# Prologue and end of a recurrent layer: first norm in the feed-forward's tail, first sums on VectorE, biases by products, unread products in waits

**Profiler page.** One profiled execution on the slowest core, in us unless ns is written; L12 is line 12 of the kernel. 1 busy time (PEld: TensorE's weight loads), 2 busy tenths in 40 slices (PEclk: granted clock), 3 DMA queues, 4 the chain that ended last, 5 costly groups with the idle time before them and its releaser, 6 DMA issues. The chain is left out here.

```text
span 4079.9 us, 71207 instructions
## 1 busy us (share of the span) xinstructions
PE 3690.2 (90%) x21637; PEld 2818.7 (69%) x21637; DVE 2953.4 (72%) x6718; ACT 2035.7 (50%) x5168; POOL 1846.5 (45%) x1265
## 2 busy tenths in 40 slices
PE   7999999899999978999999678999999999999976
PEld 6777777777777757999999555666565566656643
DVE  6778777888888866556655357777778777777773
ACT  5777777777777755455555312333333333333321
POOL 5444444644444430000000146666666666666662
PEclk9999999999999989999999788999999999999988
DMA  5344444544444432010001200000000000000000
GB/s 149 98 108 112 98 103 109 144 124 110 116 122 122 126 98 76 31 46 31 31 31 46 103 14 19 24 25 24 25 24 25 24 25 24 25 24 24 19 19 16
DMA packets 144450, 256.58 MB, mean 63 GB/s; under 512 B 25024, under 2 KB 29888, under 8 KB 143264
## 3 DMA queue, kind: packets, MB, share of 16 engines
q1 hardware_dynamic: 144288, 254.50, 22.9%
HBM read 107.61 MB, written 33.55 MB: 35 GB/s over the span
## 5 line engine op out<-in xcount | busy, mean ns | idle before, releaser
L434 POOL TENSOR_TENSOR a_prob<-a_prob,a_rsums 128x512 f32<-128x512 f32 x512 | 539.5, 1055 | 781.9 <-DVE a_rsums L612 781.8
L1374 POOL TENSOR_TENSOR c_S<-c_S,c_rT 128x1024 f32<-128x1024 f32 x256 | 603.6, 2358 | 323.6 <-DVE c_S L1693 323.6
L506 ACT ACTIVATE a_prob<-a_t,a_tmin 128x256 f32<-128x256 f32 x1024 | 512.6, 501 | 367.3 <-DVE a_tmin L605 366.1
L1693 DVE TENSOR_TENSOR_SCAN c_S<-c_wT,c_vb 128x512 f32<-128x512 f32 x512 | 625.1, 1221 | 44.6 <-issue 2.7
L1688 DVE TENSOR_TENSOR c_vb<-c_kT,c_vb 128x510 f32<-128x510 f32 x512 | 351.3, 686 | 294.1 <-PE c_vb L1884 271.6
L601 DVE SCALAR_TENSOR_TENSOR a_ps_s<-a_ps_s,a_mask 128x512 f32<-128x512 f32 x512 | 357.4, 698 | 180.7 <-PE a_ps_s L702 112.5
L605 DVE CUSTOM_DVE_ANT_0 a_t<-a_ps_s,a_mneg 128x256 f32<-128x256 f32 x1024 | 394.2, 422 | 60.1 <-issue 0.7
L712 PE MATMUL a_ps_t<-w_ident,a_prob 128*128 128x128 f32 x2048 | 323.5, 282 | 27.3 <-ACT a_probT L516 18.0
L1884 PE MATMUL c_vb<-c_vhl,c_spread 128*128 128x512 f32 x512 | 296.2, 588 | 45.7 <-DVE c_S L1693 33.2
L976 PE MATMUL b_ps<-b_ln_high,b_w_high 128*128 128x256 f32 x1024 | 290.9, 284 | 17.6 <-DVE b_ln_low L918 17.6
L702 PE MATMUL a_ps_s<-a_stack 96*128 96x256 f32 x1024 | 230.3, 307 | 82.4 <-DMA a_stack<-a_parts_qk 65.3
(11 more groups left out here) (232 smaller groups left out, 9582.6 us busy)
## 6 DMA issues: line engine op xcount, KB each, us to landing
a_stack<-a_parts_qk SPq DMA_DIRECT2D x768, 128.0 KB, 2.4
w_x_in<-x SPq DMA_DIRECT2D x48, 512.0 KB, 3.9
x<-a_xb SPq DMA_DIRECT2D x32, 512.0 KB, 2.8
w_x_in<-in_x SPq DMA_DIRECT2D x16, 512.0 KB, 3.6
a_xb<-in_x SPq DMA_DIRECT2D x16, 512.0 KB, 3.6
a_enc<-in_ctx SPq DMA_DIRECT2D x16, 512.0 KB, 4.4
a_xb<-x SPq DMA_DIRECT2D x16, 512.0 KB, 3.6
b_shared<-in_w SPq DMA_DIRECT2D x16, 512.0 KB, 4.6
```

The lines of the kernel that those rows point to most:

```text
L434: nc.gpsimd.tensor_tensor(prob[:, h % 4, :, :], prob[:, h % 4, :, :], rsums[:, h, :].unsqueeze(2).to_broadcast([P, TC, T]), ALU.mult).then ...
L506: op = nc.scalar.activation(prob[:, n % 4, tc, :], t[:, n % 2, tc, :], ACT.Exp, bias=tmin[:, n, tc:tc + 1], scale=-1.0, accum_out=psums[:, ...
L1374: nc.gpsimd.tensor_tensor(S[:, n % 4, :, :], S[:, n % 4, :, :], rT[:, par, :, :], ALU.mult).then_inc(z_ready, 1)
L1693: nc.vector.tensor_tensor_scan(flat(pair(S[:, n % 4, :, :], i)), flat(pair(wT[:, par, :, :], i)), flat(x), 0.0, ALU.mult, ALU.add).then_in ...
```

**Old kernel.**

- median of 3 runs: 4081.64 us (4079.44 to 4081.74)
- profiled execution: its time: 4082.07 us
- profiled execution: its span: 4079.9 us
- busy: PE, DVE, ACT, POOL: 3690.2, 2953.4, 2035.7, 1846.5 us
- last product of the feed-forward starts: 2281.30 us
- first engine instruction of the recurrent layer: 2285.70 us
- first product of the recurrence: 2373.06 us
- last use of GpSimd in the recurrence starts: 4009.45 us
- mean granted TensorE clock: 0.948 of full

**Reference program.**

```
xa  = layernorm(x)                                   # first norm, "ln1"
sx  = concat([state, xa[:, :-1]]) - xa               # shift by one token
xxx = xa + sx * maa_x
t   = tanh(xxx @ maa_w1)                             # 5 groups of 32
m_j = t_j @ maa_w2_j          for j in w, k, v, r, g # K = 32, 512 channels
x_j = xa + sx * (maa_j + m_j)                        # maa_j is the bias
w = exp(-exp(time_decay + tanh(x_w @ decay_w1) @ decay_w2))
k, r, v, g = x_k @ Wk, x_r @ Wr, x_v @ Wv, silu(x_g @ Wg)
each token: out = r . (faaaa * k v^T + s);  s = k v^T + w * s
y = groupnorm(out);  x = x + (y * g) @ Wo
xc = layernorm(x);  sxc = shift(xc) - xc             # second norm, "ln2"
x = x + sigmoid((xc + sxc*fmaa_r) @ fWr) * (relu((xc + sxc*fmaa_k) @ fWk)^2 @ fWv)
```

**Change tried.**

- Feed-forward: VectorE's `normalise` also runs in the last item, on the recurrent layer's first item; GpSimd has the power for it. The recurrent layer's body for k = -2 has no norm any more.
- Prologue: item 0's shift, the scaling by maa_x and the sum are made by VectorE (`first_shift`: one 128x1024 subtraction and four 128x256 scaled sums); the five sums with xa (128x1024) and r*k (`first_rk`, 128x1024) too. k's sum comes before w's.
- The bias rows: 20 products of one row by 128 columns on TensorE (`bias_rows`; 8 ahead of t, 12 ahead of the first mixes) and 5 copies 1x512 on VectorE. The 20 small transfers are gone and Wk's transfer stands ahead of decay_w1's.
- ScalarE's copies of Wv (`late_weights`), its copy of `centred` and TensorE's `constants` come later, in the body for k = -1.
- `keep_clock`: unread products 128x128 of the identity with itself into PSUM, by the table `KEEP`: 4 in body -2, 14, 6 and 5 in body -1, and 8, 20, 8, 16 and 20 in the last body. In the last body TensorE also waits for the last scan at n = 1.

```diff
+    MIX_0 = ("k", "w", "r", "v", "g")
+    KEEP = {-2: {14: 4}, -1: {2: 14, 6: 6, 8: 5}, B: {1: 8, 4: 20, 5: 8, 8: 16, 11: 20}}
...
                 def item(it, last):
                     gelu(it)
-                    if not last:
-                        normalise(it + 1)
+                    normalise(it + 1)
...
-            body(-2, ("ln1", "norm", "t"), 0)
+            body(-2, ("norm", "t"), 0)
...
                 sp.dma_start(same_in[:, :], d["same_head"]).then_inc(consts_loaded, 16)
+                load_weight("Wk")
                 load_weight("decay_w1")
-                sp.wait_ge(bias_ready, 1)
-                for j in range(NMIX):
-                    row, place = MIX_AT["wkvrg"[j]]
-                    for c in range(KC):
-                        sp.dma_start(mix2[row + DM:row + DM + 1, place, c * P:(c + 1) * P],
-                                     biases[KC * j + c:KC * j + c + 1, :]).then_inc(mix2_loaded, 16)
-                for n in ("decay_w2", "Wk", "Wv", "Wr"):
+                for n in ("decay_w2", "Wv", "Wr"):
                     load_weight(n)
...
+                        if before(k, 0) and i == 1 and what != "mw":
+                            nc.vector.drain()
+                            for m in ("k", "w") if what == "mk" else what[1]:
+                                xj = xmix[:, (MIX.index(m) + 1) % 2, :, :]
+                                nc.vector.tensor_tensor(xj, xj, xaT[:, :, 1:T + 1], ALU.add).then_inc(xj_ready, 1)
...
+                def first_shift(k):
+                    dve.wait_ge(emptied["act"], units.emptied(k + 2, "xaT1"))
+                    nc.vector.tensor_tensor(sx[:, :, :], xaT[:, :, 0:T], xaT[:, :, 1:T + 1], ALU.subtract)
+                    nc.vector.drain()
+                    for c in range(KC):
+                        op = nc.vector.scalar_tensor_tensor(xmix[:, 0, c, :], sx[:, c, :], col(w["cols"], "maa_x", c),
+                                                            xaT[:, c, 1:T + 1], ALU.mult, ALU.add)
+                    op.then_inc(xxx_ready, 1)
+                def first_rk(k):
+                    dve.wait_ge(emptied["act"], units.emptied(k + 2, "r1"))
+                    nc.vector.tensor_tensor(rkT[:, :, :], rT[:, 0, :, :], kT[:, 0, :, :], ALU.mult).then_inc(rk_ready, 1)
...
+                def bias_rows(names):
+                    for name in names:
+                        row, place = MIX_AT[name]
+                        to = (flat(acc) if place < 2 else flat(pair(vb, 0)))[row + DM:row + DM + 1, place % 2 * C:place % 2 * C + C]
+                        for c in range(KC):
+                            op = nc.tensor.matmul(to[:, c * P:(c + 1) * P], col(w["cols"], "maa_" + name, c), w["ident"][:, :],
+                                                  start=True, stop=True)
+                    op.then_inc(bias_filled, 1)
+                def keep_clock(n):
+                    for _ in range(n):
+                        nc.tensor.matmul(vb[:, 2, 0:P], w["ident"][:, :], w["ident"][:, :], start=True, stop=True)
...
                 def body(k, parts, par):
                     for n in range(RS):
+                        if before(k, -1) and n == AT["sx"] + 1:
+                            bias_rows("wk")
+                        if before(k, 0) and "front" in parts and n == 0:
+                            bias_rows("rvg")
+                        if last(k) and n == 1:
+                            pe.wait_ge(scanned, k * 2 * RS)
+                        if before(k, 0) or last(k):
+                            keep_clock(KEEP[k].get(n, 0))
...
-                    if isinstance(k, int) and k == -2:
-                        constants()
+                        if "front" in parts and before(k, 0) and n == 4:
+                            constants()
```

More of the change, by code:

```diff
@@ L1377, in body @@
                             back(k, n, 1 - par)
-                        if n == (RK_0 if first(k) else AT["rk"]) and "front" in parts:
+                        if n == (RK_0 if first(k) else AT["rk"]) and "front" in parts and not before(k, 0):
                             pool.wait_ge(emptied["act"], table_of(k).emptied(k + 2, "r1"))
@@ L1381, in body @@
                                                     ALU.mult).then_inc(rk_ready, 1)
-                        if "front" in parts:
+                        if "front" in parts and not before(k, 0):
                             for name, at in zip(MIX, ADD_XA_0 if first(k) else ADD_XA):
@@ L1386, in body @@
                         if "ln1" in parts and n == step_of(k, "ln1_root"):
-                            inverse_deviation("ln1", k + 3)
-                        if "norm" in parts:
+                            inverse_deviation("ln1", k + 2)
+                        if "norm" in parts and not before(k, -1):
                             if n == AT["sx"]:
@@ L1557, in body @@
                         if "ln1" in parts and n == step_of(k, "ln1_norm"):
-                            act.wait_ge(rstd_ready["ln1"], k + 3)
+                            act.wait_ge(rstd_ready["ln1"], k + 2)
                             normalise("ln1", x_in, x_in)
-                        if n == AT["scale_x"] and "norm" in parts:
-                            scale_x(k + 3)
+                        if n == AT["scale_x"] and "norm" in parts and not before(k, -1):
+                            scale_x(k + 2)
                         take(k, fills_of(k, n)[0], parts, par)
+                        if "front" in parts and before(k, 0) and n == 4:
+                            late_weights()
+                        if "front" in parts and before(k, 0) and n == 8:
+                            take_centred()
                     take(k, fills_of(k, RS - 1)[1], parts, par)
@@ L1710, in body @@
                             take(k, fills_of(k, n - 1)[1], parts, par)
+                        if before(k, -1) and n == AT["sx"] + 1:
+                            first_shift(k)
+                            bias_rows("wk", 1)
+                        if before(k, 0) and "front" in parts and n == 4:
+                            bias_rows("rvg", 2)
+                        if before(k, 0) and "front" in parts and n == AT["rk"] + 1:
+                            first_rk(k)
                         if "wkv" in parts:
@@ L1735, in _ @@
             def _(pe):
-                nc.tensor.transpose(vb[0:KC * NMIX, 0, 0:P], w["cols"][:, COL_AT["maa_w"]:COL_AT["maa_w"] + KC * NMIX],
-                                    w["ident"][:, :]).then_inc(bias_filled, 1)
+                def bias_rows(names):
+                    for name in names:
+                        row, place = MIX_AT[name]
+                        to = (flat(acc) if place < 2 else flat(pair(vb, 0)))[row + DM:row + DM + 1, place % 2 * C:place % 2 * C + C]
[6 more added lines that the diff above has]
+                        nc.tensor.matmul(vb[:, 2, 0:P], w["ident"][:, :], w["ident"][:, :], start=True, stop=True)
                 def constants():
@@ L1787, in fill @@
                         m = MIX.index(what)
-                        pe.wait_ge(xj_ready, NMIX * k + (m + 1 if name == "g1" else NMIX + m + 1))
+                        at = (MIX_0 if before(k, 0) else MIX).index(what)
+                        pe.wait_ge(xj_ready, NMIX * k + (at + 1 if name == "g1" else NMIX + at + 1))
                         if what == "v":
@@ L1792, in fill @@
                     elif what == "xaT":
-                        pe.wait_ge(xhat_ready["ln1"], k + 3)
+                        if not before(k, -1):
+                            pe.wait_ge(xhat_ready["ln1"], k + 2)
                         op = to_channel_layout(k, name, x_in)
@@ L1852, in fill_together @@
                         pe.wait_ge(emptied["act"], units_0.emptied(k + 2, "Xt") if first(k) else units.emptied(k + 1, "t"))
-                        pe.wait_ge(mix2_loaded, 16 * NMIX * (KC + 1))
+                        pe.wait_ge(mix2_loaded, 16 * NMIX)
+                        pe.wait_ge(bias_ready, 1)
+                    if name == "mr0" and before(k, 0):
+                        pe.wait_ge(bias_ready, 2)
                     if second == "dec20":
```

27 lines of the change are left out of this document (15 added, 12 removed).

**After the run.** Change in run time: -0.47%.

The changed kernel takes 4060.34 us (median of 5 runs, 4056.67 to 4068.05), the kernel before 4081.62 (4079.44 to 4081.74). The ratio is 0.9953, 95% interval [0.9942, 0.9964]: 21.3 us faster. Timed once more beside later versions it took 4065.99 against 4080.56 for the kernel before (0.9965 [0.9953, 0.9977]), 14.6 us less. The profiled execution of 4058.82 us has a span of 4056.2.

What follows compares the result with a forecast made beforehand. No engine alone bounds the loop bodies; prologue and end are single-file chains whose waits lower TensorE's clock. Prologue -19.7 and end +2.2 gave -17.5 against 4082.07: 4064.5 us, range 4056 to 4072 for 8 in 10.

Steps and rivals of the forecast that it cites:

- (1): Prologue up to t's start: no wait for a norm any more, t from 2294.3 instead of 2301.71; -7.4 (-7.7 to -6.9).
- (2): Prologue, t itself: products ahead bring the clock up part of the way, 5.64 to 4.3 us; -1.3 (-2.1 to 0).
- (3): Prologue, t's end to the mixes: 12 bias products beside tanh outlast it; -3.2 (-4.3 to -0.7).
- (4): Prologue, mixes to k's first product: 14 unread products end last, not VectorE; 8.95 to 7.0 us, -2.0 (-3.4 to +1.4).
- (11): End, eight unread products ahead of o, held behind mv1: late by 0.7 to 2.5, o shorter; +0.3 (-1.0 to +1.0).
- (12): End, 20 unread products ahead of kk lie behind mg1 and the scaled sums, not in the gap; +4.4 (+2.3 to +5.0).
- (6): Prologue, r: its sum moves from GpSimd to VectorE, -0.9, its product is faster, -1.5; together -2.4 (-2.8 to -0.9).
- A: Rival: every TensorE product from the first transposes on runs at 2.4 GHz; 4058.6 us, 15 in 100.
- B: Rival: the 20 products ahead of kk get in front of the scaled sums' end, kk 7.12 straight away; 4057.4 us, 10 in 100.
- C: Rival: unread products run but the clock rises and falls where it did; 4074.9 us, 10 in 100.
- E: Rival: no gain, because another wait, say a late weight, takes the prologue's place; 4082 us, 2 in 100.
- D: Rival: unread lists outlast their gaps at half clock; 4092.3 us, slower from 0.36 us per product on; 3 in 100.

Runs made afterwards that it cites:

- version with one count: Changed kernel without the prologue's unread products, 34 skipped names counted up in one step per engine, the end's lists inside waits: 4050.74 us (0.9929).

**Why the prediction was near, step by step.**

The forecast was -17.5, its range held the median, and the two changed stretches moved by -19.2 in the profiled execution. The rest of the distance to 4060.34 lies in the stages that the change leaves alone; the second timing, with -14.6, missed the forecast the other way. The mechanism in the end was right. In the prologue the sum, -19.7 for -20.3, came out by luck: 2.5 too much in step (1), 2.7 too little in (2) to (4).

| step | predicted | measured | how |
|---|---|---|---|
| (1) t's start | -7.4 (-7.7 to -6.9) | -4.9 | 20.0 to 15.1 |
| (2) and (3) t to mixes | -4.5 | -6.0 | 12.0 to 6.0 |
| (4) mixes to k | -2.0 (-3.4 to +1.4) | -3.2 | 8.95 to 5.76 |
| (5) and r's sum, k to r | -2.6 | -2.6 | 16.6 to 14.0 |
| r's product and (7), r to v | -2.4 | -3.0 | 15.95 to 12.9 |
| (8) v to the first product | -0.8 | -0.65 | 17.9 to 17.2 |
| (9) y | -1.7 | -1.8 | zT from 15.5 to 13.7 |
| (11) and half of (10), zT to xcT | -0.1 | 0.0 | 18.2 to 18.2 |
| the other half of (10), xcT to the sums' end | -0.4 | -0.5 | 7.8 to 7.3 |
| (12) sums' end to the end of kk | +4.4 | +3.7 | 10.2 to 13.9 |

**Step (1) failed.** "The transposes (1.94, from about 2287.1)" was wrong: they started 8.5 us behind the feed-forward's last read, which is 2290.2 on the scale of the kernel before, 3.1 later. In my account TensorE came straight from the barrier; it had 34 names to skip. The version with one count shows it: t at 12.2, which is 2293.9 on that scale, where the sum had 2293.9 to 2294.7. The norm's removal alone was worth 1.6 ahead of t.

**Steps (2) to (4) were undersized.** In (2) I let t bring up its clock in part; it was up before t, which took 3.8 with all its rows, -1.8 for -1.3. In (3) the 12 later ones ended at 2296.5, ahead of the last tanh at 2297.6: the low bound, -4.3, was the case. In (4) the 14 products did end last, as forecast, at the full clock in this profile; 7.0 was a fair middle of what five profiles show (5.8 to 8.5). What (4) had wrong is VectorE's chain: not 2.6 but 3.4 behind the mixes, as k's 3.42 idle us without unread products show, so at the full clock the 14 outlast it by 0.3 only.

**What the unread products are for** was the weakest argument. Terms (2), (4), (5) and (6) rested partly on them; without any, the start is the same to 0.3 us. What the prologue's clock comes from is not shown. The waits are shorter even so (ahead of k 3.42 for 5.16 in the kernel before, ahead of r 1.81 for 3.38), and the moment of a fall or a rise differs from one execution to the next. The Trainium skill, page "TensorE: Matmul & The Clock Gate", Part 1 ("HAM oscillation"), has bursts with waits between them begin low; k at 9.30 behind 3.42 idle us, begun at a granted clock of 0.50, agrees, and r at 7.15 behind 1.81 shows a wait that did no harm.

**The end went as forecast.** (11) and (12) name the takes of mv1 and mg1. Behind mg1 the list costs 4.3; behind mv1 o starts 1.7 later and is 2.0 shorter than without unread products; moved ahead of the takes, both lists pay. Of the rivals, A was half true (t, the mixes, k, r, y and o at the full clock, the first half of g and the 20 products not), B is out (the 20 start 0.3 behind the eighth sum), C too (in the end, kk takes 7.14 behind 24 unread products in its wait and 9.17 without them), E by 21.3 us, and D's price of 0.36 per product was exceeded only by single lists: 4 in 1.57, 8 in 3.65, 14 in 6.11.

**What to carry to other kernels.**

Work that only keeps the clock up belongs inside a wait: look up what the engine takes in order between the wait's beginning and that work, since one skipped name whose buffer is still held moves it from the wait's front to its back, and its whole time onto the path. When a wait is removed, ask what the engine had been doing unseen in its cover; here it was 34 drains. And before crediting filler, or any work, for the clock, run the kernel without it and look at more than one profile: here the start was the same without any unread product, and the clock rose earlier or later in the same code.

**What the runs showed of the hardware that was not expected.**

The clock's fall has its own timing from execution to execution: the same 14 products at the same place took 3.39, 5.02 and 6.11 us, and the first half of g's products 3.69 or 5.38 behind the same 2.14 us of idleness. A skipped name costs 0.13 us by a drain and its answer, 34 of them 4.3. A product with a single output row (8 bias products in 2.68 us, 0.34 each, at a clock of 0.50) took over two thirds of the time of one with 128 rows (8 y products in 3.76, 0.47 each, at the low clock in the earlier trace rows).
